# Mixture's return on one core: expert rows added into a table with one row per token

### What does this kernel compute?

```python
P = N * K                                     # N = 4096 tokens, K = 2 experts for each
capacity = int(CAP_RATIO * N * K / E) + 1     # E = 8, 1281 slots for each expert
k_probs, k_idx = jax.lax.top_k(softmax(xf @ router_w.T), K)
k_probs = k_probs / jnp.sum(k_probs, axis=-1, keepdims=True)
...
buf = jnp.zeros((E, capacity, H)).at[flat_e, slot].add(dispatched)
h = jax.nn.silu(jnp.einsum('ech,ehf->ecf', buf, w1))
out_buf = jnp.einsum('ecf,efh->ech', h, w2)
pair_out = out_buf[flat_e, slot] * keep[:, None]
combined = jnp.sum(pair_out.reshape(N, K, H) * k_probs[..., None], axis=1)
...
x = _layernorm(x + combined + x)
```

### Which lines change?

The table of the return has one row per token in place of one per pair of token and rank. Each scatter adds its rows to what stands there (a DMA with an addition) in place of overwriting. The two rows of a token come from two different experts, so the first scatter of an expert waits until all 11 scatters of the expert before have landed. At the end each group has one read of 256 KB in place of two, and one matmul less. The table of zeros that is filled in the first stage is half as large.

```diff
@@ first stage, SyncE
                 for n in range(4):
                     sp.dma_start(table[:, 22 * n:22 * n + 22, :], void[0:120, :, :]).then_inc(filled, 16)
+                for n in range(2):
                     sp.dma_start(returns[:, 16 * P * n:16 * P * n + 16 * P], zero[:, :]).then_inc(filled, 16)
@@ mixture, SyncE
         def gather(c):
-            for k in range(TOP_K):
-                sp.dma_start(ab[:, c % 4, k, :, :],
-                             parts[1][k, :, 4 * c:4 * c + 4, :]).then_inc(al[c % 4], 16)
+            sp.dma_start(ab[:, c % 4, :, :], parts[1][:, 4 * c:4 * c + 4, :]).then_inc(al[c % 4], 16)
@@ mixture, GpSimd
         for e in range(E):
             for q, (t0, n) in enumerate(CHUNK):
                 pool.wait_ge(s_ev, NQ * e + q + 1)
+                if e > 0 and q == 0:
+                    pool.wait_ge(back[(e - 1) % 3], 16 * NT * ((e - 1) // 3 + 1))
                 for t in range(t0, t0 + n):
                     at = xg[0:TS, e % 3, t, P:P + 1].bitcast(I32)
                     pool.indirect_dma_start(parts[3], bass.IndirectOffsetOnAxis(ap=at, axis=0),
-                                            yo[0:TS, e % 2, t, :], None, bounds_check=TOP_K * NB * P - 1,
-                                            oob_is_err=False).then_inc(back[e % 3], 16)
+                                            yo[0:TS, e % 2, t, :], None, bounds_check=NB * P - 1,
+                                            oob_is_err=False, compute_op=ALU.add).then_inc(back[e % 3], 16)
@@ mixture, TensorE
         for c in range(NC):
-            pe.wait_ge(al[c % 4], 32 * (c // 4 + 1))
+            pe.wait_ge(al[c % 4], 16 * (c // 4 + 1))
...
             pe.matmul(out, idn2[:, :], xs[:, 4 * c:4 * c + 4, 0, 0:P], start=True, stop=False)
-            pe.matmul(out, idn[:, :], ab[:, c % 4, 0, :, :], start=False, stop=False)
-            pe.matmul(out, idn[:, :], ab[:, c % 4, 1, :, :], start=False, stop=True).then_inc(s_z, 1)
+            pe.matmul(out, idn[:, :], ab[:, c % 4, :, :], start=False, stop=True).then_inc(s_z, 1)
@@ the table and what the slots carry as destination
-    pairs = nc.dram_tensor("pairs", (2 * NB * P, P), F32, kind="Internal").ap()
+    sums = nc.dram_tensor("sums", (NB * P, P), F32, kind="Internal").ap()
...
-    d["pairs"] = np.arange(2 * NB * P, dtype=np.int32).reshape(2, P, NB).transpose(1, 0, 2)
+    tokens = np.arange(NB * P, dtype=np.int32).reshape(P, 1, NB)
+    d["tokens"] = np.broadcast_to(tokens, (P, 2, NB))
```

More of the change, by code:

```diff
@@ L273, in dispatch @@
             if n == first:
-                pool.wait_ge(core.filled, 128)
+                pool.wait_ge(core.filled, 96)
                 pool.wait_ge(rt.ready, rt.n_ready)
@@ L1610, in mixture @@
     late = Tiles(core, name, "left")
-    hid, ab, y_t = late.sb("hid", [P, 2, F, 4 * TS]), late.sb("ab", [P, 4, TOP_K, CT, P]), late.sb("y", [P, 2, CT, P])
+    hid, ab, y_t = late.sb("hid", [P, 2, F, 4 * TS]), late.sb("ab", [P, 4, CT, P]), late.sb("y", [P, 2, CT, P])
     p = core.banks
@@ L1618, in mixture @@
     s_h, s_si, s_y, s_ev = sem("hidden_done"), sem("silu_done"), sem("expert_done"), sem("expert_gated")
-    back = sem("pairs_sent", 3)
-    al = sem("pairs_loaded", 4)
+    back = sem("rows_added", 3)
+    al = sem("sums_loaded", 4)
     lo = 2 * NB
@@ L2032, in build_decoder @@
     slots = nc.dram_tensor("slots", (8 * 1320, P + 2), F32, kind="Internal").ap()
-    pairs = nc.dram_tensor("pairs", (2 * NB * P, P), F32, kind="Internal").ap()
-    parts = (slots.rearrange("(e s) d -> e s d", e=8), pairs.rearrange("(k p t) d -> k p t d", k=2, p=P),
-             slots, pairs)
+    sums = nc.dram_tensor("sums", (NB * P, P), F32, kind="Internal").ap()
+    parts = (slots.rearrange("(e s) d -> e s d", e=8), sums.rearrange("(p t) d -> p t d", p=P), slots, sums)
     core.filled = core.tiles.sem("tables_filled")
@@ L2039, in build_decoder @@
                            d["own_head"], d["ident"],
-                           (slots.rearrange("(p n) d -> p n d", p=120), pairs.rearrange("(p n) d -> p (n d)", p=P),
+                           (slots.rearrange("(p n) d -> p n d", p=120), sums.rearrange("(p n) d -> p (n d)", p=P),
                             core.filled))
@@ L2049, in build_decoder @@
                          d["w_rep"], d["b_qk"], d["quarter"], d["wv2"], d["wo2"], d["pair_rows"], d["causal"], l0a)
-    routing = Routing(core, "L1r", "left", parts, [d[n] for n in ("before", "experts", "router", "first_slot", "pairs")])
+    routing = Routing(core, "L1r", "left", parts, [d[n] for n in ("before", "experts", "router", "first_slot", "tokens")])
     l1x = softmax_attention(core, "L1x", "left", [bank[k] for k in (5, 2, 3, 0, 6, 7, 4, 1)], AfterTrig(l0f, l1a),
```

### Where does the old version spend its time?

One profiled execution on the slowest core, in us unless ns is written; L12 is line 12 of the kernel. 1 busy time (PEld: TensorE's weight loads), 2 busy tenths in 40 slices (PEclk: granted clock), 3 DMA queues, 4 the chain that ended last, 5 costly groups with the idle time before them and its releaser, 6 DMA issues.

```text
span 1271.1 us, 31842 instructions
## 1 busy us (share of the span) xinstructions
PE 1072.4 (84%) x12021; PEld 834.1 (66%) x12052; DVE 700.2 (55%) x1992; ACT 628.1 (49%) x1467; POOL 581.6 (46%) x1107
## 2 busy tenths in 40 slices
PE   4999989999889999999687888788888832999955
PEld 3788756666678888888455555566655521999942
DVE  2767647987644554456445554478888850211203
ACT  3666536777633333333266666466656511444413
POOL 1544424775410000012447665446677773466643
PEclk9999959999999999999899999899999865999978
DMA  8500003000000000000000000040111004122224
GB/s 248 178 3 2 3 16 103 15 15 14 3 15 1 1 1 1 1 1 1 23 2 1 2 2 2 7 151 25 34 37 44 30 27 78 35 55 36 59 88 133
DMA packets 44825, 47.41 MB, mean 37 GB/s; under 512 B 7466, under 2 KB 37957, under 8 KB 43300
## 3 DMA queue, kind: packets, MB, share of 16 engines
q1 hardware_dynamic: 39092, 38.32, 10.8%
q0 software_dynamic: 4864, 6.08, 1.7%
q10 hardware_dynamic: 720, 0.98, 0.3%
HBM read 25.42 MB, written 21.45 MB: 37 GB/s over the span
## 4 chain that ended last, share of the span: by engine, by line
PE 54%; DVE 19%; issue 11%; POOL 6%; ACT 6%; DMA 2%; ACTq 0%; POOLq 0%; SPq 0%; DVEq 0%
PE bank L35 18%; PE bank L1723 6%; PE bank L352 4%; DVE L1x_nmax L655 4%; DVE L0x_nmax L655 3%; PE bank L1142 3%; PE bank L1163 2%; PE bank L373 2%; ACT L1a_probs L917 2%; PE bank L1424 2%; POOL slots L280 2%; PE bank L1172 1%; PE bank L436 1%; PE bank L1181 1%; PE bank L842 1%
## 5 line engine op out<-in xcount | busy, mean ns | idle before, releaser
L1670 POOL DMA_INDIRECT pairs<-L1f_yo,L1f_xg x88 | 87.8, 998 | 74.8 <-DVE L1f_yo L1807 49.7
L35 PE MATMUL bank<-L0f_a_high,L0f_h_high 128*128 128x512 f32 x256 | 102.1, 399 | 3.9 <-DVE L0f_a_low L28 3.9
L655 DVE TENSOR_REDUCE L0x_nmax<-bank 128x4 bf16<-128x512 f32 x128 | 81.2, 676 | 38.0 <-PE bank L373 38.0
L1371 POOL TENSOR_TENSOR L0f_vare<-L0f_mv,C_eps 128x4 f32<-128x4 f32 x8 | 2.2, 277 | 217.1 <-DVE L0f_mv L1531 217.1
L35 PE MATMUL bank<-L0f_a_high,L0f_h_low 128*128 128x512 f32 x256 | 100.6, 393 | 0.0
L35 PE MATMUL bank<-L0f_a_low,L0f_h_high 128*128 128x512 f32 x256 | 100.5, 392 | 0.0
L655 DVE TENSOR_REDUCE L1x_nmax<-bank 128x4 bf16<-128x512 f32 x128 | 81.3, 677 | 30.0 <-PE bank L373 30.0
L516 ACT ACTIVATE L1x_probs<-bank 128x512 f32<-128x512 f32 x128 | 73.0, 603 | 24.9 <-PE bank L357 24.8
L516 ACT ACTIVATE L0x_probs<-bank 128x512 f32<-128x512 f32 x128 | 73.1, 603 | 19.9 <-PE bank L357 19.9
L1723 PEld LDWEIGHTS bank<-L1f_w,L1f_hid 128*120 128x120 f32 x704 | 80.0, 183 | 1.0
L1723 PE MATMUL bank<-L1f_w,L1f_hid 128*120 128x128 f32 x704 | 80.6, 273 | 0.0
(11 more groups left out here) (305 smaller groups left out, 3126.8 us busy)
## 6 DMA issues: line engine op xcount, KB each, us to landing
slots<-L0a_void SPq DMA_DIRECT2D x4, 1340.6 KB, 17.5
L1f_xg<-slots SPq DMA_DIRECT2D x8, 670.3 KB, 6.5
pairs<-L0a_zero SPq DMA_DIRECT2D x4, 1024.0 KB, 18.3
L1f_w<-in_e SPq DMA_DIRECT2D x2, 2048.0 KB, 10.9
L1f_ab<-pairs SPq DMA_DIRECT2D x16, 256.0 KB, 3.8
L0x_c<-in_ctx SPq DMA_DIRECT2D x32, 64.0 KB, 2.3
L1x_c<-in_ctx SPq DMA_DIRECT2D x32, 64.0 KB, 2.3
C_xs<-C_xs SPq DMA_DIRECT2D x32, 64.0 KB, 1.8
```

Source lines behind the costliest of these rows:

```text
L35: mm = pe.matmul(out, w.bitcast(F32R), x.bitcast(F32R), start=start and k == 0, stop=stop and k == 2)
L655: dve.tensor_reduce(nmax[:, m % 2, 32 * g:32 * g + 4], bank_of("rows", m, g).rearrange("p (h k) -> p h k", k=P), AX_X, ALU.max, negate=Tru ...
L1670: pool.indirect_dma_start(parts[3], bass.IndirectOffsetOnAxis(ap=at, axis=0), yo[0:TS, e % 2, t, :], None, bounds_check=TOP_K * NB * P - 1 ...
```

### How long did it take before?

| what | value |
|---|---|
| median of three runs | 1264.43 us (1262.57 to 1269.64) |
| the profiled execution: time, span | 1273.15 us, 1271.1 us |
| TensorE busy | 1072.4 us, 84% |
| VectorE, ScalarE, GpSimd busy | 55%, 49%, 46% |
| the 88 scatters of the return (GpSimd) | 87.8 us busy, mean 998 ns |
| the 16 reads of the returned rows | 256.0 KB each, median 3.8 us to landing |
| fills of the return table with zeros | 4 of 1024.0 KB, median 18.3 us |
| fills of the slot table | 4 of 1340.6 KB, median 17.5 us |

### What did the forecast say?

TensorE was taken to bound the mixture up to its last expert, then scatters, landing, read and tail; 6 us saved less 2.5 added gave some 3.5 us faster, about 1261 us, range 1254 to 1280.

### Faster or slower?

New time over old: 1.0246, so slower.

The changed kernel took 1298.11 us (1297.06 to 1300.09) where the kernel before took 1263.85 us beside it: ratio 1.0246, 95% interval 1.0207 to 1.0285, slower. (The quotient of the two medians is 1.0271, inside that interval.) The profiled execution after has a span of 1295.3 us, before 1271.1 us. The profiled execution of before is a long one for its kernel, and most of the difference between 24 us in the spans and 34 us in the medians lies ahead of the mixture's scatters, which start at 1087.5 us before and at 1078.0 us after.

A forecast was written before the change was run, and what follows sets the result against it.

The forecast's parts named there:

- an adding scatter was priced by its landing alone: At the last scatter: reading its row before writing makes the landing 3 to 4 us instead of 2.27, about 1.5 us.
- the sentence on the other side: Rival in the mixture: adding scatters lose GpSimd's 1.3 us cadence; at 2.0 us each, about 1310 us; slower by over 0.5%: 0.25.
- earlier experts' waits cost nothing, the next chunk's slack takes them: At turns between experts: waits hidden while the landing stays under some 3.2 us; beyond, up to 1 us at the last expert.
- the shorter end: After the last expert's scatters: one read and one matmul less per group save together about 6 us.
- The 2.2 us for the third matmul of the first two groups: In the tail's first two groups: dropping the third matmul, 1.71 us at low clock and 0.87 later, gives back about 2.2 us.
- later reloads would start to bind: In the tail's later groups: at a two-matmul cadence of 1.74 us buffer reloads start to bind; 3.5 us estimated from this part.
- The half fill: At the start, filling a table of zeros half as large: meets no wait that is counted, 0 us.

### Why was the prediction wrong?

**The main cause.** A scatter that adds keeps GpSimd 1.59 us instead of 1.00 us, and starts come 1.90 us apart instead of 1.30. Eleven of them take 20.9 us, and TensorE needs 18.0 us for an expert, so the engine that ran beside the path became the path. With the addition put alone into the kernel before, the 88 scatters took 165.3 us from first to last instead of 139.4, and the kernel took 1293.89 us where the kernel before took 1265.64 beside it. With the addition alone taken out of the changed kernel, so that a token's second row overwrites its first, it took 1257.79 us, 0.9912 of the kernel before (0.9875 to 0.9948).

**The sum, from the traces.** Longer issue: 165.3 - 139.4 = +25.9 us. Waits between experts on top of that: 179.9 - 165.3 = +14.6 us. The end from the last scatter on: 37.4 - 44.2 = -6.8 us. Together +33.7 us, where 34.3 us (1298.11 - 1263.85) were measured. The 14.6 us can also be counted at the turns themselves: the seven are 3.6 to 5.3 us from start to start, 27.9 us together, and 27.9 - 7 x 1.90 = 14.6.

**The step that failed: an adding scatter was priced by its landing alone, "3 to 4 us in place of 2.27, about 1.5 us on the path", with GpSimd's cadence of 1.3 us kept.** The landing was about as forecast, 3.20 us for the last scatter and 0.93 us more than before. The issue was not asked about in the sum. It stood only in the sentence on the other side, at 2.0 us for each scatter and 1310 us in the end. The measured 1.90 us and 1298 us are that case; every outcome slower by over 0.5% together had been given a chance of 0.25. The range ended at 1280 us and missed by 18.

What the trace of the kernel before did show was how little room there was. GpSimd issued 11 scatters at 1.30 us, 14.3 us, in each 18.0 us. An issue more than 0.34 us longer (18.0 / 11 - 1.30) uses that up, and everything beyond it counts eleven times for each expert. With the wait between experts the room is smaller still: a turn takes at least 3.6 us from start to start in the changed kernel, so the other ten steps have 14.4 us, 1.44 us each, 0.14 more than 1.30. For a form of DMA that no row priced, that bound should have set the width of the range.

**The step that followed from it: "earlier experts' waits cost nothing, the next chunk's slack takes them".** The slack was GpSimd's idle time, 2.98 us of it ahead of each expert, and the longer issue had eaten it. So each of the seven turns shows the landing in full: the two starts around a turn are 3.6 us apart or more instead of 1.90, which is where the 14.6 us come from. One of the seven, 4.10 us between starts, is put down by the profile to `yo`, but VectorE had that chunk done at 1095.2 us, the last scatter of the expert before (start 1097.06) landed after 3.2 us, at 1100.3, and the next one started at 1101.16; it was the landing as well. The other turns, too, start some 0.85 us behind a landing. That the wait is free where the slack exists was right. With the wait alone in the kernel before, and with the wait kept in the changed kernel without its addition, first to last stayed at 139.4 us. The median of the former was 5 us above the kernel before all the same, but its executions had a lower granted clock: held against executions of the kernel before at the same clock they are 0.4 us above them.

The Trainium skill, in "DMA: Bandwidth & Descriptors", section "Two DMAs through the same engine are not ordered", says that the order an author can rely on is the completion semaphore, and that the issuing engine has to wait on it before it sends a DMA that depends on an earlier one. By that section of the Trainium skill the wait can't be dropped; no run here tried to.

**The step that held: the shorter end, forecast at 6 us with the landing left out.** It is best read up to the last group's norm on ScalarE, which started at 1262.10 us before. In the changed kernel, and in the changed kernel without its addition, it started at:

```profile
1288.49 1.50 ACT L1786 ACTIVATE L1f_y<-bank,L1f_nmr,L1f_rstd 128x128 f32<-128x128 f32 x4 [0.57 <-DMA out<-L1f_y]
```

```profile
1246.48 1.50 ACT L1786 ACTIVATE L1f_y<-bank,L1f_nmr,L1f_rstd 128x128 f32<-128x128 f32 x4 [0.28 <-DMA out<-L1f_y]
```

From the start of the last scatter that is 35.2 us before, 30.6 after and 29.5 without the addition (last scatter at 1216.98 us). So the end became shorter by 4.7 us, which is 5.6 us with the landing's extra 0.93 us left out, and by 5.7 us in the kernel without the addition, whose time was 7.9 us below the kernel before. The other 2.2 of the 6.8 us lie behind the last norm, where the change touches nothing (9.0 us before, 6.8 after). The kernel before with the addition alone, with its two reads for each group, has 7.1 us there, so these 2.2 us are not the change's and were in no forecast.

Inside this step the working was less exact than its total. The 2.2 us for the third matmul of the first two groups stand against 1.71 + 0.87 = 2.6 us by the times that it named. That later reloads would start to bind came partly true: TensorE sat idle 3.46 us ahead of the fifth group (before 1.39), the weight load of the sixth waited 0.88 us, and those of the last two not at all. Behind the fifth group's wait TensorE's clock fell, which was not forecast: the first pair of matmuls of the sixth group took 1.71 us instead of 0.86, at a mean granted clock of 0.53 between 1278 and 1281 us (one half is 1.2 GHz). Before, the clock stayed up there.

**The half fill, forecast at 0.** The stretch ahead of the first scatter neither confirms nor denies it. The two traces with the half fill reach the first scatter at 1078.0 and 1077.6 us, those with the full fill at 1087.5, 1085.1, 1079.7 and 1077.6 us. The spread goes with how long TensorE's clock was low between 100 and 200 us (mean granted 0.83 in the first of the four, 1.00 in the changed kernel without the addition), and a full fill reached the early time too.

### What carries over to other kernels?

When a change turns an operation into another form of it (a DMA that also adds), price its issue on the engine that sends it as well as its landing, and ask how much longer it may get before that engine becomes the bound: here 0.34 us of room against 0.60 us of surcharge. A wait that is hidden in an engine's idle time is hidden only as long as the same change doesn't fill that time. Halving what is read back was worth some 6 us; it would be kept where the sum over the two experts can be made without adding in the DMA.

### What did the runs show of the hardware?

- An indirect scatter of 120 rows of 512 bytes that adds takes GpSimd 1593 ns, a plain one 998 ns. The adding one grows with its rows: with 64 rows it takes 1402 ns. The plain scatters of 128 rows in the stage before take 972 ns, so from 120 to 128 rows a plain one shows no growth; fewer rows were not measured. All 88 adding issues of a kernel lie within 1583 and 1650 ns, and the one behind 22.42 us of idle time took 1.64 us, so a queue that is still full of earlier scatters is not what makes them long.
- The adding form is sent in more packets for the same bytes. The 152 plain scatters of the kernel before (88 of the return, 64 that fill the slots) make 4864 packets, 32 each if all are alike. With the 88 adding there are 14720, so 144 for each adding one; with 64 rows 9088, so 80.
- The Trainium skill, in "DMA: Bandwidth & Descriptors", section "SWDGE vs HWDGE vs iDMA", says that descriptors of DMAs from GpSimd are computed by software on that engine's cores. The longer issue with more packets fits that, but no run here looks inside an issue. In its section "Anatomy of one DMA — SWDGE (gpsimd) path" the Trainium skill calls the generation of descriptors small, with many to be had before the cost shows. The plain scatters fit that, 972 ns with 128 rows and 998 with 120; the adding ones don't, with 595 ns more at 120 rows and 191 ns between 64 and 120, and the measurement decides.
- The landing of an adding scatter, from its start, was 2.7 to 5.1 us with a median of 3.3 us in the changed kernel.
